# Six local-attention layers in one pipeline, the feed-forward cut into pieces beside the attention steps

## The chip, the cores and the metric

The kernel runs on one core of one Trainium2 chip. The metric is the device time of one execution in microseconds (us), the median of several runs; less is better. Engines are named as the profile names them: PE (matrix products, with PEld for its weight loads), DVE (vector), ACT (activation functions and copies), POOL (GpSimd), SP (the queue that issues every DMA here).

## The reference, cut to what matters

The input is 2 sequences of 1,024 rows of 128 numbers. Four blocks follow one another, each with a residual and a layer norm behind it: a WKV recurrence, a feed-forward in 4-bit blocks, a causal attention, and a stack of six layers of local attention with feed-forward. Only that stack is changed. Its core:

```python
for i in range(6):
    x = attn_layer(shift_tokens(x), Wqkv[i], q_scale[i], k_scale[i], Wo[i]) + x
    x = ffn_layer(shift_tokens(x), ln_g[i], ln_b[i], W1[i], b1[i], W2[i], b2[i]) + x

def attn_layer(x, Wqkv, qs, ksc, Wo):        # 16 heads of 64, windows of 32 rows
    q, k, v = split(x @ Wqkv, 3)
    q, k = l2norm(q) * qs, l2norm(k) * ksc   # per head
    q = q * cos * scale + rotate_half(q) * sin * scale
    k = k * cos / scale + rotate_half(k) * sin / scale
    return local_attention(q, k, v) @ Wo     # a window sees itself and the one before it

def ffn_layer(x, g, bln, W1, b1, W2, b2):    # 341 hidden columns
    a, gate = split((layernorm(x) * g + bln) @ W1 + b1, 2)
    return a * gelu(gate) @ W2 + b2
```

`shift_tokens` takes the upper 64 columns from the row above. So a tile of 128 rows needs the last rows of the tile before it in its own sequence, and nothing of later tiles.

## The kernel before, in words

`local_stage` holds the six layers. The two sequences are cut into 8 tiles each, 16 tiles per layer, taken in turn from the two sequences; tiles 2j and 2j+1 are a pair (the same rows of both sequences). Each engine has its own program, in order, and the programs meet at semaphores; nothing but the written order and these waits sets when work runs.

Each layer runs in two phases. In the attention phase a function `step(tm2, tm1, t, t1, t2, t3, t4)`, written once for each engine, does one stage of work for each of seven neighbouring tiles: ACT copies the input of tile t+4 (L1277), PE turns tile t+3 (L1045), tile t+2 is projected to Q and K and normalised, t+1 gets its K turned and its similarities, t gets its probabilities turned and mixed with the values, t-1 is turned, t-2 goes through the output projection. One step per tile, a loop of two steps for most of them. In the feed-forward phase, after the last step, each pair of tiles passes shift (L1114, L1115), moments and norm (L1566 to L1578), turning (L1120), two products with W1 (L1127), Gelu (L1421), gating (L1584), product with W2 (L1137) and residual (L1589). The next layer's first step waits for the residual of its tiles.

In a step, DVE does eight operations over 128x1024 numbers: sums of squares of Q and K (L1491, each with a floor, L1493), the norms applied to Q and K (L1498, from PSUM), the cosine parts of both (L1505, all operands in SBUF), maximum and subtraction for the softmax (L1511, L1513), its total (L1518), and the scaling of the mixed values (L1527). POOL does the sine parts of Q and K as two half-width products each (L987, after a tiny operation L985) and adds them to the cosine part (L992). ACT squares Q and K out of PSUM (L1293), makes the inverse norms (L1299, L1301), and copies every turned tile from PSUM to SBUF (K: L1328). The eight PSUM banks are shared: `sim_ps` (banks 0, 1) holds Q and then the similarities, `kv_ps` (2, 3) K and then the mixed values, `turn_ps` (4, 5) everything that is turned, `v_ps` (6) values, `small_ps` (7) the rest.

The weights lie once in SBUF. SP reloads them at the seam of two layers: Wqkv and the scales while the feed-forward runs, Wo after the last output projection, and the feed-forward's 13 pieces (L867 to L876) after the last product with W2. ACT's two function tables (L1349 for Exp and Ln, L1426 for Gelu) are loaded once per layer each.

Of the kernel before, what the change touches and what calls it, by code (L numbers as in the profile page):

```python
# [9 lines left out]
ALU = mybir.AluOpType  # L10
ACT = mybir.ActivationFunctionType
AX = mybir.AxisListType
# [812 lines left out]
class LocalFront:  # L825
# [5 lines left out]
    def __init__(self, nc, ctx, consts, mask, shift, rotary, Wqkv, q_scale, k_scale, Wo, ln_g, ln_b, W1, b1, W2, b2):  # L831
# [15 lines left out]
        self.wqkv_loaded, self.scale_loaded, self.wo_loaded, self.ffn_loaded, self.cleared = st.sems(  # L847
            "wqkv_loaded scale_loaded wo_loaded ffn_loaded cleared")

    def load_projections(self, sp, l):  # L850
        sp.dma_start(self.wqkv[:], self.dram[0][l]).then_inc(self.wqkv_loaded, 16)
# [26 lines left out]
    def load_first(self, sp):  # L878
# [4 lines left out]
        self.load_projections(sp, 0)  # L883
# [14 lines left out]
def local_stage(nc, psum, consts, front, xa, xb):  # L898
# [3 lines left out]
    with ExitStack() as ctx:  # L902
# [5 lines left out]
        wqkv_loaded, scale_loaded, wo_loaded, ffn_loaded = front.wqkv_loaded, front.scale_loaded, front.wo_loaded, front.ffn_loaded  # L908
# [3 lines left out]
        xs_t = st.sbuf("xs_t", [P, 2, WINDOW + P + 1])  # L912
# [6 lines left out]
        turned = st.sbuf("turned", [P, 2, INNER])  # L919
# [15 lines left out]
        xn_t = st.sbuf("xn_t", [P, 2 * P])  # L935

        in_pairs = lambda t: t[:].rearrange("p a n -> p (a n)")[:, 0:12 * P].rearrange("p (u i t) -> p u i t", u=2, i=3)
        gelu, hid_t = in_pairs(squares), in_pairs(turned)
# [10 lines left out]
        (shift_psum, stats_done, aggr_done, var_done, rstd_done, xn_done, xnt_psum, xnt_ready, gate_psum, gelu_done,  # L949
         hid_done, down_psum, ffn_added, xs_cleared, keys_cleared, ones_ready) = st.sems(  # L950
            "shift_psum stats_done aggr_done var_done rstd_done xn_done xnt_psum xnt_ready gate_psum gelu_done "
            "hid_done down_psum ffn_added xs_cleared keys_cleared ones_ready")
        flat = psum[:].rearrange("p b n -> p (b n)")
        sim_ps, kv_ps, turn_ps = flat[:, 0:1024], flat[:, 1024:2048], flat[:, 2048:3072]
        v_ps, small_ps = psum[:, 6, :], psum[:, 7, :]

# [3 lines left out]
        K, Q = 0, 1  # L960

        def tile(l, i, n):

            return n % 2, i + n // 2, l * NT + 2 * i + n

        AHEAD = (-2, -1, 0, 1, 2, 3, 4)


        up_banks = [[psum[:, i, :].rearrange("p (g t) -> p g t", g=2) for i in banks] for banks in ((0, 1, 6), (2, 3, 5))]
        down_ps = psum[:, 4, 0:2 * P]  # L970
        shift_bank = lambda first: v_ps[:, 0:DIM] if first else small_ps[:, 0:DIM]

        xnt_bank = lambda par, first: psum[:, 1, 0:2 * P] if first else up_banks[par][0].rearrange("p g t -> p (g t)")[:, 0:2 * P]
        last_wo_ps = psum[:, 5, :]
        HALF = HEAD_DIM // 2

        def rope(eng, t, which, done, sin, cos, roped_done):

            s, j, N = t
            tab = tables[:, 2 * (1 - which) + 1, j, :].rearrange("p (o d) -> p o d", o=1)  # L980
            eng.wait_ge(roped_done, N + 1)
            eng.wait_ge(done, N + 1)
            if eng is nc.gpsimd:

                eng.tensor_tensor(hold_p[:], consts.zero[:], consts.zero[:], ALU.add)  # L985
            for half in (0, HALF):
                eng.tensor_tensor(heads(turned[:, which, :])[:, :, half:half + HALF],  # L987
                                  heads(normed[:, which, s, :])[:, :, HALF - half:HEAD_DIM - half],
                                  tab[:, :, half:half + HALF].to_broadcast([P, HEADS, HALF]), ALU.mult).then_inc(sin, 1)
            eng.wait_ge(sin, 2 * N + 2)  # L990
            eng.wait_ge(cos, N + 2)
            eng.tensor_tensor(roped[:, which, s, :], roped[:, which, s, :], turned[:, which, :], ALU.add).then_inc(roped_done, 1)  # L992
# [750 lines left out]
```

## Time and profile before

| what | us |
|---|---|
| median of 3 runs | 2261.59 (2259.53 to 2264.48) |
| the profiled execution | 2277.25 |
| its span, first to last instruction | 2275.2 |
| PE busy in the span | 1915.9 (84%) |
| DVE busy | 1762.1 (77%) |
| ACT busy | 1294.4 (57%) |
| POOL busy | 1218.3 (54%) |

Busy times are sums over stages with different limits; matmuls are pipelined, and the distance between the starts of two groups of matmuls says more on PE than their busy time. In rows of the timeline the first column is the start in us from the span's start, the second the time from the start of the first to the end of the last instruction of the group, xN their count, and square brackets give the idle time ahead of the group and what ended it.

### The profile page before, as it was taken

What the parts mean: (1) busy time and instruction counts of PE and PEld (TensorE: products, weight loads), DVE (VectorE), ACT (ScalarE), POOL (GpSimd) and SP (SyncE); (2) the same over time, 40 slices, a digit from 0 to 9 for tenths busy, and PEclk for the clock granted to TensorE, in tenths of its full rate; (3) what the DMA queues carried; (4) which work ended last, traced back from release to release, by engine and by line L of the source; (5) the groups of instructions that cost most, each with busy time, mean ns of one, the idle gap of its engine ahead of it and who ended that gap; (6) DMA issues with size and microseconds to landing.
All of it is one profiled execution on the core that took longest, in us unless ns stands there. A gap on an engine that the chain in (4) does not pass through costs nothing. (4 is left out here: it accounts for less than half of the span.)

```text
span 2275.2 us, 52737 instructions
## 1 busy us (share of the span) xinstructions
PE 1915.9 (84%) x20373; PEld 1367.3 (60%) x20373; DVE 1762.1 (77%) x2501; ACT 1294.4 (57%) x2170; POOL 1218.3 (54%) x972
## 2 busy tenths in 40 slices
PE   3268599999699999699999699998699998699995
PEld 2145356668366668366667366667366676466675
DVE  7896579895489996589976589885688975789875
ACT  2133466764476764567763576763577753677652
POOL 2123566661576662576752667652676641766641
PEclk7598899999799999899999899999899999999998
DMA  0002022222122221122221122231122230122220
GB/s 24 10 0 77 17 57 69 60 67 65 27 60 71 56 73 57 29 74 55 74 59 56 43 58 73 56 75 48 35 69 62 65 92 23 43 68 64 65 55 19
DMA packets 92470, 122.13 MB, mean 54 GB/s; under 512 B 27500, under 2 KB 41776, under 8 KB 91568
## 3 DMA queue, kind: packets, MB, share of 16 engines
q1 hardware_dynamic: 92336, 120.24, 20.4%
q8 instruction: 97, 1.59, 0.3%
q14 instruction: 37, 0.30, 0.0%
HBM read 20.03 MB, written 1.05 MB: 9 GB/s over the span
## 5 line engine op out<-in xcount | busy, mean ns | idle before, releaser
L992 POOL TENSOR_TENSOR local_roped<-local_roped,local_turned 128x1024 f32<-128x1024 f32 x192 | 474.3, 2470 | 98.0 <-DVE local_roped L1505 87.1
L987 POOL TENSOR_TENSOR local_turned<-local_normed,local_tables 128x512 f32<-128x512 f32 x384 | 501.7, 1328 | 0.0
L1050 PE MATMUL psum<-front_wqkv,local_xs_t 128*128 128x512 f32 x768 | 383.3, 645 | 56.4 <-DVE local_probs L1513 51.8
L1505 DVE TENSOR_TENSOR local_roped<-local_normed,local_tables 128x1024 f32<-128x1024 f32 x192 | 388.6, 2024 | 6.8 <-DVE local_normed L1498 2.4
L985 POOL TENSOR_TENSOR local_hold_p<-all_zero 128x1 f32<-128x1 f32 x192 | 110.8, 577 | 477.6 <-DVE local_normed L1498 477.6
L1491 DVE TENSOR_REDUCE local_sums<-local_squares 128x16 f32<-128x1024 f32 x192 | 233.1, 1214 | 154.7 <-ACT local_squares L1293 154.7
L1498 DVE TENSOR_TENSOR local_normed<-psum,local_rnorm 128x1024 f32<-128x1024 f32 x192 | 233.8, 1218 | 75.8 <-ACT local_rnorm L1301 75.8
L1050 PEld LDWEIGHTS psum<-front_wqkv,local_xs_t 128*128 128x128 f32 x768 | 150.0, 206 | 233.5 <-issue 188.7
L1063 PE MATMUL psum<-all_ident,local_roped 128*128 128x128 f32 x1536 | 211.6, 282 | 93.1 <-POOL local_roped L992 93.1
L1063 PEld LDWEIGHTS psum<-all_ident,local_roped 128*128 128x128 f32 x1536 | 177.2, 144 | 167.8 <-POOL local_roped L992 88.6
L1293 ACT ACTIVATE local_squares<-psum 128x1024 f32<-128x1024 f32 x192 | 196.3, 1023 | 108.2 <-PE psum L1050 107.4
L1334 ACT ACTIVATE local_probs<-local_probs 128x1024 f32<-128x1024 f32 x96 | 101.5, 1058 | 225.3 <-DVE local_probs L1513 225.3
L1328 ACT COPY front_k_t<-psum 64x1024 f32<-64x1024 f32 x192 | 193.2, 1006 | 41.0 <-PE psum L1063 39.9
L1079 PEld LDWEIGHTS psum<-front_k_t,local_q_t 128*32 128x32 f32 x6144 | 156.0, 109 | 97.5 <-issue 86.8
L1079 PE MATMUL psum<-front_k_t,local_q_t 128*32 128x128 f32 x6144 | 207.5, 276 | 4.9 <-ACT front_k_t L1328 4.8
L1096 PE MATMUL psum<-front_v_span,local_probs_t 128*32 128x128 f32 x6144 | 202.9, 274 | 1.7 <-issue 1.7
L1058 PE MATMUL psum<-front_wqkv,local_xs_t 128*128 128x512 f32 x384 | 197.5, 596 | 3.0 <-ACT local_v_rows L1309 3.0
L1109 PE MATMUL psum<-front_wo,local_o_t 128*128 128x128 f32 x1536 | 190.9, 278 | 0.0
L1109 PEld LDWEIGHTS psum<-front_wo,local_o_t 128*128 128x128 f32 x1536 | 182.5, 194 | 1.7 <-issue 1.2
L1096 PEld LDWEIGHTS psum<-front_v_span,local_probs_t 128*32 128x32 f32 x6144 | 164.2, 110 | 17.2 <-issue 17.2
L1473 POOL TENSOR_TENSOR local_var_eps<-local_mean_var,all_eps 128x2 f32<-128x2 f32 x48 | 9.3, 194 | 274.7 <-DVE local_mean_var L1571 274.7
L1511 DVE TENSOR_REDUCE local_top<-psum 128x16 f32<-128x1024 f32 x96 | 116.6, 1214 | 40.0 <-PE psum L1079 40.0
(207 smaller groups left out, 3136.0 us busy)
## 6 DMA issues: line engine op xcount, KB each, us to landing
front_v_span<-local_v_rows SPq DMA_DIRECT2D x576, 128.0 KB, 2.4
front_v_span<-local_v_rows SPq DMA_DIRECT2D x360, 64.0 KB, 2.0
front_wqkv<-in_L_ffn_Wqkv SPq DMA_DIRECT2D x6, 1536.0 KB, 6.5
front_wo<-in_L_ffn_Wo SPq DMA_DIRECT2D x6, 512.0 KB, 3.8
front_w<-in_L_ffn_W SPq DMA_DIRECT2D x6, 341.0 KB
rwkv_xin<-in_L_attn_x SPq DMA_DIRECT2D x2, 512.0 KB, 3.8
all_rotary<-in_rotary SPq DMA_DIRECT2D x1, 1024.0 KB, 6.5
out<-final_y SPq DMA_DIRECT2D x2, 512.0 KB, 3.2
```

The lines of the kernel that those rows point to most:

```text
L987: eng.tensor_tensor(heads(turned[:, which, :])[:, :, half:half + HALF], heads(normed[:, which, s, :])[:, :, HALF - half:HEAD_DIM - half], ...
L992: eng.tensor_tensor(roped[:, which, s, :], roped[:, which, s, :], turned[:, which, :], ALU.add).then_inc(roped_done, 1)
L1050: mm = pe.matmul(dst[:, c:c + 512], xs_t[:, s, WINDOW:WINDOW + P], wqkv[:, part * INNER + c:part * INNER + c + 512], start=True, stop=True)
L1058: pe.matmul(v_ps, xs_t[:, s, WINDOW:WINDOW + P], v_w[:, e], start=True, stop=True).then_inc(v_psum, 1)
L1063: mm = pe.transpose(dst[:, c * P:(c + 1) * P], roped[:, which, s, c * P:(c + 1) * P], consts.ident[:])
L1079: mm = pe.matmul(sim_ps[rows, c * 2 * SPAN:(c + 1) * 2 * SPAN], q_t[:, c, rows], k_t[:, s, c, :, w * WINDOW:w * WINDOW + SPAN], start=Fals ...
L1096: mm = pe.matmul(kv_ps[rows, c * P:(c + 1) * P], probs_t[:, c, rows], v_span[:, s, w, :, c * HEAD_DIM:(c + 1) * HEAD_DIM], start=True, sto ...
L1109: mm = pe.matmul(dst[:, 0:DIM], o_t[:, c, :], wo[:, c, :], start=(c == 0), stop=(c == PAIRS - 1))
L1293: act.activation(squares[:, which, :], src, ACT.Square).then_inc(done, 1)
L1491: dve.tensor_reduce(sums[:, which, s, :], heads(squares[:, which, :]), AX.X, ALU.add).then_inc(summed, 1)
L1498: dve.tensor_tensor(heads(normed[:, which, s, :]), heads(src), by_head(rnorm[:, which, s, :]), ALU.mult).then_inc(done, 1)
L1505: dve.tensor_tensor(heads(roped[:, which, s, :]), heads(normed[:, which, s, :]), tab, ALU.mult).then_inc(cos, 1)
```

## The change: what it does

The two phases are gone. One `step` per engine now takes eleven neighbouring tiles, t-6 to t+4. The attention's stages stand at t-2 to t+4 as before, in another order within the step and with the Q projection and its square moved to the end of the step before. At every second step the pieces of one pair's feed-forward come in: shift, moments and norm at t-3 (even steps), turning at t-4 (odd), the last third of the W1 products with its Gelu at t-5 (even), the other two thirds with their Gelus, the W2 product and the residual at t-6 (odd). The tiles of all six layers form one sequence: the first tiles of layer l+1 enter the step while the last of layer l are still in it. Wqkv is reloaded in three parts, each when its last use in the layer is over; the 13 feed-forward pieces are still loaded after the layer's last W2 product, and ACT waits for them in the same step, ahead of the scaled copy of the next layer's first pair. The rotary tables of the next layer are made by POOL one tile at a time, one at every second step. ACT changes its table twice per pair. `gelu` now writes into `hid_t`, and the W1 products lie in banks 4, 5 and 6, so the values of the next tile wait for `hidden` of bank 6 and the turning of K for `hidden` of banks 4 and 5. Six steps of sixteen run in a loop of two, ten are written out, and the layers are a loop around them (on POOL all sixteen are written out).

```diff
+        def in_layer(eng, step, l):
+            with eng.Fori(0, 3) as i:
+                for u in range(2):
+                    step(*inside(l, i, BODY + u))
+        def looped(eng, step, begin):
+            stages(step, begin)
+            with eng.Fori(0, DEPTH - 1) as l:
+                in_layer(eng, step, l)
+                for k in range(BODY + 6, BODY + NT):
+                    step(*across(l, k))
...
             def _(sp):
+                    keep_values(Tile(l, 0, 22))
+                    sp.wait_ge(down_psum, TILES * l + TILES)
+                    front.load_ffn(sp, l + 1)
+                    move_values(Tile(l, 0, 22))
...
             def _(pe):
+                def step(m6, m5, m4, m3, m2, m1, t, p1, p2, p3, p4):
+                    if pair(m6):
+                        if p1:
+                            pe.wait_ge(qt_ready, p1.N + 1)
...
+                        up((0, 1), up_psum)
+                    if p1:
+                        if pair(m6):
+                            pe.wait_ge(hid_done, 3 * m6.M + 1)
+                        elif pair(m5):
+                            pe.wait_ge(xnt_ready, m5.M + 1)
...
+                        values(p1, 0)
+                    if m2:
...
+                        project_out(m2)
+                    if p1:
+                        pe.wait_ge(qt_ready, p1.N + 1)
+                        pe.wait_ge(k_roped, p1.N + 2)
+                        if pair(m6):
+                            pe.wait_ge(hid_done, 3 * m6.M + 3)
+                        turn_qk(p1, K, kt_psum)
+                    if p2:
...
+                        project(p2, 1, kv_ps, wk_loaded, k_psum)
+                    if p1:
+                        pe.wait_ge(v_ready, 2 * p1.N + 1)
+                        values(p1, 1)
...
+                        turn_mixed()
...
+                        onto_mask(p1)
+                    if pair(m4):
...
+                            mm = pe.transpose(v_ps[:, s * P:(s + 1) * P], xn[:, s, :], consts.ident[:])
...
+                        similarities(p1, lower)
...
+                        turn_probs(t)
+                    if pair(m3):
...
+                        pe.matmul(dst, consts.shift[:, 0, :], xb[:, :, m3.j + 1, DIM // 2:DIM], start=True, stop=False)
+                    if pair(m6):
+                        pe.wait_ge(hid_done, 3 * m6.M + 3)
...
+                        mm.then_inc(down_psum, 1)
+                    if p1:
+                        similarities(p1, upper)
...
+                        mix(t, lower)
...
+                        turn_qk(p2, Q, qt_psum)
+                    if t:
+                        mix(t, upper)
+                    if pair(m5):
+                        pe.wait_ge(xnt_ready, m5.M + 1)
...
+                        up((2,), up_psum)
+                    if p3:
+                        if p1:
+                            pe.wait_ge(sim_sub, p1.N + 1)
...
+                        project(p3, 0, sim_ps, wq_loaded, q_psum)
...
             def _(act):
+                    if pair(m6):
+                        gelu(m6, 0, 2 * m6.M + 2)
+                        gelu(m6, 1, 2 * m6.M + 2)
+                        act.preload_act_table_set("natural_log_exp_and_others")
...
+                    if pair(m4):
+                        if m4.at % NT == 1:
+                            act.wait_ge(ffn_loaded, FFN_LOADS * m4.l + FFN_LOADS)
...
+                    if pair(m5):
+                        act.preload_act_table(ACT.Gelu)
+                        act.wait_ge(ffn_added, TILES + m5.M)
+                        gelu(m5, 2, 2 * m5.M + 1)
+                    if p3:
+                        square(p3, Q, sim_ps, q_psum, q_sq)
...
             def _(pool):
+                    if p2:
+                        pool.wait_ge(tables_done, p2.M + 1)
+                        sines(p2, Q, q_normed, q_sin, k_roped, p2.N + 1)
+                        add(p2, Q, q_sin, q_cos, q_roped)
+                        sines(p2, K, k_normed, k_sin, q_roped, p2.N + 2)
+                    if pair(m3):
+                        pool.wait_ge(aggr_done, 2 * m3.M + 2)
...
+                    if p2:
+                        add(p2, K, k_sin, k_cos, k_roped)
...
             def _(dve):
+                    if m2:
...
+                    if p2:
+                        l2norm(p2, Q, sim_ps, q_rnorm, q_normed)
+                        dve.wait_ge(tables_done, p2.M + 1)
+                        cosine(p2, Q, q_normed, q_cos)
+                        square_sum(p2, K, k_sq, k_sum, k_floor)
+                    if t:
...
+                        dve.reciprocal(total[:, t.s, :], total[:, t.s, :]).then_inc(total_inv, 1)
+                    if p2:
+                        l2norm(p2, K, kv_ps, k_rnorm, k_normed)
+                    if pair(m6):
+                        dve.wait_ge(down_psum, m6.M + 1)
...
+                    if pair(m3):
+                        dve.wait_ge(shift_psum, m3.M + 1)
...
+                    if p1:
...
+                        dve.tensor_tensor(heads(probs[:, p1.s, :]), heads(sim_ps), by_head(top[:, p1.s, :]), ALU.subtract).then_inc(sim_sub, 1)
+                    if p2:
+                        cosine(p2, K, k_normed, k_cos)
+                    if pair(m3):
+                        dve.wait_ge(rstd_done, m3.M + 1)
...
+                            for half, src in enumerate((xb[:, s, m3.j + 1, 0:64], small_ps[:, s * 64:(s + 1) * 64])):
+                                dve.tensor_scalar(xn[:, s, half * 64:(half + 1) * 64], src, mean_var[:, s, 0:1], rstd[:, s:s + 1],
+                                                  ALU.subtract, ALU.mult).then_inc(xn_done, 1)
+                    if t:
...
+                        dve.tensor_tensor(heads(mixed[:]), heads(kv_ps), by_head(total[:, t.s, :]), ALU.mult).then_inc(mixed_done, 1)
+                    if pair(m5):
+                        hidden(m5, 2, 3 * m5.M + 1)
+                    if p3:
+                        square_sum(p3, Q, q_sq, q_sum, q_floor)
+                    if pair(m5):
+                        for i in range(2):
+                            hidden(m5, i, 3 * m5.M + i + 2)
```

## Rows read from the trace of the kernel before

**Rows 1.** Windows: us, then busy us (count) per engine, clock, DMA share, GB/s.

```profile
702.59:718.97 16.38, 15.67 (x191) 10.99 (x191) 14.97 (x15) 11.54 (x20) 11.01 (x9) 1.00 0.26 65
862.53:915.94 53.41, 49.81 (x380) 43.53 (x376) 34.66 (x128) 21.41 (x42) 12.05 (x20) 1.00 0.17 51
872.12:875.18 3.06, 3.06 (x20) 2.63 (x19) 1.93 (x11) 1.01 (x1) 0.89 (x2) 1.00 0.17 33
243.32:282.00 38.68, 20.27 (x113) 10.65 (x113) 20.11 (x21) 18.69 (x38) 25.38 (x19) 0.77 0.09 23
243.32:2254.42 2011.10, 1787.60 (x19776) 1278.09 (x19776) 1565.49 (x2073) 1223.45 (x2052) 1146.31 (x888) 0.97 0.22 57
```

**Rows 2.** Timeline of PE and PEld in one attention step.

```profile
702.59 3.70 PE L1050 MATMUL psum<-front_wqkv,local_xs_t 128*128 128x512 f32 x8 [0.66 <-DVE local_probs L1513]
706.12 1.02 PE L1058 MATMUL psum<-front_wqkv,local_xs_t 128*128 128x512 f32 x2
706.98 1.04 PE L1063 MATMUL psum<-all_ident,local_roped 128*128 128x128 f32 x8
707.86 1.95 PE L1109 MATMUL psum<-front_wo,local_o_t 128*128 128x128 f32 x16
...
718.98 0.69 PE L1050 MATMUL psum<-front_wqkv,local_xs_t 128*128 128x512 f32 x1 [0.72 <-DVE local_probs L1513]
...
710.19 0.86 PEld L1103 LDWEIGHTS psum<-all_ident,local_mixed 128*128 128x128 f32 x8 [0.45 <-ACT front_k_t L1328]
```

**Rows 3.** Timeline of PE in the feed-forward phase, one pair.

```profile
883.27 2.86 PE L1127 MATMUL psum<-local_xn_t,front_w 128*128 128x256 f32 x12 [0.21 <-ACT local_xn_t L1415]
885.97 1.50 PE L1137 MATMUL psum<-front_w,local_turned 128*128 128x128 f32 x12
```

**Rows 4.** Timeline of ACT: the copy of K, squares, one Gelu, a table load.

```profile
708.11 2.02 ACT L1328 COPY front_k_t<-psum 64x1024 f32<-64x1024 f32 x2 [0.32 <-PE psum L1063]
...
706.33 1.02 ACT L1293 ACTIVATE local_squares<-psum 128x1024 f32<-128x1024 f32 x1 [0.69 <-PE psum L1050]
...
912.91 0.46 ACT L1421 ACTIVATE local_squares<-psum,front_b_col 85x256 f32<-85x256 f32 x1
913.39 1.28 ACT L1349 ACT_TABLE_LOAD   x1
914.69 0.19 ACT L1351 COPY local_xs_t<-all_zero 128x2 f32<-128x2 f32 x1
```

**Rows 5.** Timeline of DVE in the same attention step.

```profile
708.97 1.21 DVE L1491 TENSOR_REDUCE local_sums<-local_squares 128x16 f32<-128x1024 f32 x1
710.21 0.43 DVE L1493 TENSOR_SCALAR local_sums<-local_sums 128x16 f32<-128x16 f32 x1
```

**Rows 6.** Timeline of POOL in the same attention step.

```profile
713.00 2.37 POOL L992 TENSOR_TENSOR local_roped<-local_roped,local_turned 128x1024 f32<-128x1024 f32 x1 [1.16 <-DVE local_roped L1505]
...
716.46 2.49 POOL L987 TENSOR_TENSOR local_turned<-local_normed,local_tables 128x512 f32<-128x512 f32 x2
```

**Rows 7.** Timeline at a layer's end: POOL makes tables, DVE the norms.

```profile
905.34 4.95 POOL L1455 TENSOR_TENSOR local_tables<-all_rotary,front_qk_scale 128x512 f32<-128x512 f32 x4
...
905.41 1.25 DVE L1578 TENSOR_SCALAR local_xn<-all_xb,local_mean_var,local_rstd 128x64 f32<-128x64 f32 x1
906.58 0.33 DVE L1578 TENSOR_SCALAR local_xn<-psum,local_mean_var,local_rstd 128x64 f32<-128x64 f32 x1
906.83 1.05 DVE L1578 TENSOR_SCALAR local_xn<-all_xb,local_mean_var,local_rstd 128x64 f32<-128x64 f32 x1
```

**Rows 8.** The seam of two layers: SP's first and last weight issue, a small DMA, PE.

```profile
916.12 0.34 SPq L867 DMA_DIRECT2D front_w<-in_L_ffn_W  x1
...
923.13 0.25 SPq L876 DMA_DIRECT2D front_w<-in_L_ffn_b  x1
...
rwkv_decay<-in_L_attn_time_decay SPq DMA_DIRECT2D x1, 0.5 KB, 3.0
...
919.51 0.47 PE L1045 MATMUL psum<-all_ident,local_xs 128*128 128x128 f32 x1 [3.57 <-issue]
```

More of the change, by code:

```diff
@@ L960, in local_stage @@
         K, Q = 0, 1
[L962 to L973, printed above, removed]
@@ L994, in steps, with __init__, inside @@
-        def steps(l, n):
-            return [tile(l, 0, n + d) if 0 <= n + d < NT else None for d in AHEAD]
+        FFN_LOADS = 16 * 13
+        HALF = HEAD_DIM // 2
+        class Tile:
+            def __init__(self, l, i, n):
+                self.s, self.at, self.l = n % 2, n, l
+                self.j, self.N, self.M = i + n // 2, l * NT + 2 * i + n, l * TILES + i + n // 2
+                self.odd = n % 2 == 1
+        FIRST, LAST = -6, 4
+        BODY = 6
+        def inside(l, i, k):
+            return [Tile(l, i, k + d) for d in range(FIRST, LAST + 1)]
@@ new lines, in across, with pair, stages @@
+        def across(l, k, until=2 * NT):
+            row = []
+            for n in range(k + FIRST, k + LAST + 1):
+                if n < 0 or n >= until:
+                    row.append(None)
+                elif n >= NT:
+                    t = Tile(l + 1, 0, n - NT)
+                    row.append(t)
+                else:
+                    row.append(Tile(l, 0, n))
+            return row
+        def pair(t):
+            return t if t and t.odd else None
+        def stages(step, begin):
+            for k in range(begin, BODY):
+                step(*across(0, k))
@@ new lines, in in_layer @@
+        def in_layer(eng, step, l):
[8 more added lines that the diff above has]
+                    step(*across(l, k))
+            in_layer(eng, step, DEPTH - 1)
+            for k in range(BODY + 6, BODY + NT):
+                step(*across(DEPTH - 1, k, NT))
@@ L1040, in _ @@
+                for n in range(7, NT):
+                    both(Tile(DEPTH - 1, 0, n))
             @block.tensor
             def _(pe):
[L1042 to L1048 removed]
+                lower, upper = range(PAIRS // 2), range(PAIRS // 2, PAIRS)
@@ new lines, in _, with next_table @@
+                for j in range(TILES):
+                    turn_table(j)
+                stages(step, -2)
+                with pool.Fori(0, DEPTH - 1) as l:
+                    def next_table(j):
+                        if j == 0:
+                            pool.wait_ge(scale_loaded, front.CONSTANTS + 96 * l + 192)
+                        turn_table(j)
+                    for k in range(BODY, BODY + NT):
+                        step(*across(l, k))
+                        if k % 2 == 1:
+                            next_table((k - BODY) // 2)
@@ L1477, in _ @@
+                in_layer(pool, step, DEPTH - 1)
+                for k in range(BODY + 6, BODY + NT):
+                    step(*across(DEPTH - 1, k, NT))
             @block.vector
```

788 lines of the change are left out of this document (292 added, 496 removed).

## The prediction

> **What bounds the kernel now.** I read the windows first. Of the 2275.2 us span, the six layers of `local_stage` take 2011.1 us, from 243.32 to 2254.42; nothing else is touched by the change [rows 1]. A layer is a start-up, sixteen attention steps and a feed-forward phase. In the window of one attention step, 16.38 us, PE is busy for 15.67 and DVE for 14.97, so two engines are nearly full and ACT and POOL are at two thirds. In the feed-forward phase, 53.4 us, DVE, ACT and POOL are busy for 34.7, 21.4 and 12.1 us, and in the start-up of the first layer, 38.7 us, PE is busy for half the time at 0.77 of its clock. These two stretches, some 75 us in a layer of 335 us, are what the change can fill.
>
> Second, the timeline of PE in the step gives the price of each piece by the distance between starts [rows 2]. Eight passes of the Q and K projections take 706.12 - 702.59 = 3.53 us, 1.77 us each; half of the values 0.86; eight turns of K 0.88, so 0.11 a pass; the sixteen passes of the output projection 16 x 0.11 = 1.76. The step has two waits, 0.72 us for DVE ahead of the projection and 0.45 us for ACT's copy of K at PEld. Without them a step is 16.38 - 0.72 - 0.45 = 15.2 us of PE work.
>
> Third, how DVE and POOL meet. At the layer's end POOL makes four tables, 1.24 us each, while DVE norms a tile. The two norms that read SBUF take 1.25 and 1.05 us, each until a POOL operation ends; the one between them that reads PSUM takes 0.33 [rows 7]. So an SBUF-to-SBUF operation of DVE and one of POOL go one after the other, whichever comes first. The floor of a sum shows the same, 0.43 us beside POOL's products [rows 5]. This decides the forecast below.
>
> **The change part by part.** *PE.* The same work is spread: per pair 12 passes with W1 in 885.97 - 883.27 = 2.70 us (0.225 each; eight are 1.80, four 0.90), the W2 product 12 x 0.11 = 1.3 (its row: 1.50 to the last end), two turns 0.2, four shift passes 0.44 [rows 2, 3]: 4.7 us. Two steps are then 2 x 15.2 + 4.7 = 35.1 us of PE, the floor for a pair.
>
> *DVE.* Its order is fixed, so I follow it through an even step from the end of the Q projection (time 0). PE runs values 0.86 and output projection 1.76, and 1.13 us from the first turn of K (706.98) ACT starts copying (708.11): 3.75. The copy takes 2.02, the square of K 1.02 [rows 4]; DVE sums the squares of K from 6.9 on. From there DVE has seven full-width operations, at the 1.24 us from 708.97 to 710.21 [rows 5] or a little less (sum of K squares, total, norm of K, maximum, subtraction, cosine of K, mixed values): 8.5 us. Small ones: floor and reciprocal 0.6, moments and norms 1.9 (third window of [rows 1]), one `hidden` 0.45 (nearest: the Gelu over the same 256 columns, 0.46 [rows 4]): 3.0. Two port waits. The cosine of K comes while POOL, after the sine of K (2.49 [rows 6]), makes the inverse deviation (0.89 for both its operations (third window of [rows 1])): 0.45. And the norms: DVE's first SBUF norm and POOL's addition for K wait for the same cosine, so the addition, 2.37 us [rows 6], runs between the first and the second SBUF norm and the second waits for it: 2.37 less the PSUM norm in between (0.33 [rows 7]), 2.1. It could be nothing if the norms came before the cosine, or 2.4; I take 2.1, as both are released by one event. DVE ends `hidden` of bank 6 at 6.9 + 8.5 + 3.0 + 0.45 + 2.1 = 21.0.
>
> PE meanwhile ends the even step at 15.2 + 0.44 + 0.90 = 16.5 and the odd step's eight W1 passes at 18.3, and then stands before `values`, which waits for that `hidden`: 2.7 us idle. Behind it PE does the rest of the odd step: 15.2 + 0.2 + 1.3 = 16.8 (rounded), to 37.8. There DVE keeps up: the waits of that half (the norm of K before mixing, the subtraction before the Q projection) come out 0.3 to 1.0 us ahead of PE, as PE began it late. So a pair takes 37.8 us, 18.9 a step, against 16.38 before, and the phases disappear.
>
> *ACT.* Two table loads a pair. The row: a load begins 0.02 us after the Gelu's end and the next operation 1.30 us after its start [rows 4]. In the even step ACT ends the exponential at 15.7, the table at 17.0, the Gelu at 17.5, while DVE is free for `hidden` only at 20.5: hidden, with 3.0 us to spare; without the port wait this cover shrinks to 0.5. The Trainium skill (ScalarE: Activation LUTs, What ACT_TABLE_LOAD costs) adds a drain of 1380 ns to the 1283 ns, 2.66 us a switch; the rows here show no such gap on either side. By that rule the Gelu would end at 18.9, still covered in my sum, but it would take some 0.9 us a pair off the gain of the first rival below.
>
> *POOL.* Sines, additions and a table a pair (half of 1.24 us, as it has 256 columns for 512) stay near 11.5 us a step of 18.9; its addition for K ends some 0.9 us before PE turns K.
>
> *The seam.* Parts of Wqkv and Wo are issued a step ahead of their use, some 17 us, more than the 10.3 us that all 13 feed-forward pieces take below: nothing, and what is queued behind them on SP, the moves of one tile's values, is due a step later. The feed-forward pieces are not covered. They are issued after the last W2 product, in the odd step in which ACT waits for them. SP needs 923.13 - 916.12 + 0.25 = 7.3 us to issue the 13, and a small one lands 3.0 us after its issue [rows 8]: 10.3 us. Queued behind ACT's wait are the copy of Q, the exponential and the square of Q; the copy of Q would have been due some 3.5 us later anyway, so PE loses about 6.5. The jump back to the loop's head costs PE 3.57 us in the trace [rows 8], about 3.5 here. 10 us a seam, five seams; bounds 3.5 (the weights hidden) and 14 (nothing absorbed).
>
> **The sum.** Fill as in the first layer, 39 us [rows 1]. 96 steps: four without feed-forward at 16.4, 66; two with a part of it, 34; 87 at 18.9, 1644; the last three, which lack tiles ahead, 40 (between 27 and 49). The drain of the last pair through its feed-forward, 22 (above 4.7, PE's passes alone, and below 37.8, two steps; one eighth of the phase's work with every wait exposed). Seams 50. Together 1895 for 2011.1: 116 us less. The profiled execution, 2277.25 (span 2275.2 and 2 around it), would be 2161; the median of the runs stands 15.7 below the profiled one, at 2261.59, so I say 2145.
>
> **The rivals.** *First, no port loss.* If the norms get through before POOL's addition, `hidden` is ready at 18.4, PE is the bound, and a pair takes 35.4: 43.5 pairs x 2.4 = 104 us more gain, 2041. For it: only one of the two waiters can be first, and the pause is not long. Against: rows 7, where DVE met every POOL operation. With the longer table switch, 2041 + 43.5 x 0.9 = 2080.
>
> *Second, slower.* The floor of the K sum, a 128x16 operation inside SBUF, comes at 8.1 in the even step, POOL's products end near 8.5 and its addition for Q, 2.37 us, starts at 8.6. If the cosine of Q loses the port first (products and cosine in turn, as DVE also has a register to compute for its new wait), the floor comes after the addition's start and waits for its end. Everything behind it, inverse norm, norm of K, moments, maximum, is 2.1 us later, and in the odd step, where 1.0 of it is covered, 1.3. A pair is then 41.2, and 43.5 x 3.4 = 148: 2293, slower by 1.4%. It decides from 116 / 43.5 = 2.7 us a pair on. For it: the two are 0.5 us apart. Against: in rows 5 the floor got in at the first gap between POOL's operations.
>
> *Third, the seams cost more.* ACT's wait holds the whole pipeline for the 10.3 us, the moves of values behind the 13 issues come late too, and the first steps run at the lower clock that the start-up shows (0.77): 25 us a seam instead of 10, 75 more, 2220. Against: a tile's values are due a full step later.
>
> **How the numbers follow.** Forecast 0.45, first rival 0.22, second 0.18, third 0.15. The forecast's own range, from the bounds of seams, drain and last steps and 0.5 us a pair, is 2105 to 2185. The range is 2035 to 2290: it takes in the first rival whole, the third, and the second's nearer half. Two runs of this kernel differ by up to 0.2%, so a smaller difference counts as none. Faster: the forecast, the first rival, and most of the third, 0.75; same 0.03; slower 0.22, the second rival and the third's tail.
>
> **What would show it.** Norms from SBUF (0.40 us in the mean before) at about 1.4, one of two waiting for POOL. PE idle ahead of `values` about 2.7 us once a pair, put down to `hidden`. Two steps 37.8 us apart, PE's clock full throughout. Five waits of ACT for the feed-forward's weights near 10 us. I am wrong if the pair is near 35 (then PE bounds it), above 40 (then look at the floor of K), or if the loss lies at the seams.

## The result, and the profile after

The kernel takes 2108.85 us (median; 2107.73 to 2111.14) against 2260.72 of the kernel before in the same runs: a ratio of 0.933 [0.931, 0.934], 152 us less. The forecast was 2145, 116 us less.

The page of the changed kernel:

```profile
PE 1869.6 (89%) x20373; PEld 1362.4 (65%) x20373; DVE 1665.7 (79%) x2496; ACT 1372.5 (65%) x2231; POOL 1209.0 (57%) x996
...
PE   4166689999999999998999998999998999999994
...
PEclk7598899999999999999999999999999999999998
```

(Line with x: busy us, share of the span, instructions. PEclk: the granted clock in forty slices.) PE is busy for 89% of the span where it was 84%, and from the sixth slice on every slice of PE but the last is at eight or nine tenths: no start-up and no feed-forward phase shows.

The timeline of PE in the changed kernel, each start of the product with W2, of which there is one a pair (first column the start, as in [rows 3]):

```profile
592.85 1.50 PE L1254 MATMUL psum<-front_w,local_hid_t 128*128 128x128 f32 x12
...
629.51 1.50 PE L1254 MATMUL psum<-front_w,local_hid_t 128*128 128x128 f32 x12
...
666.15 1.50 PE L1254 MATMUL psum<-front_w,local_hid_t 128*128 128x128 f32 x12
...
712.22 1.50 PE L1254 MATMUL psum<-front_w,local_hid_t 128*128 128x128 f32 x12
...
1877.96 1.50 PE L1254 MATMUL psum<-front_w,local_hid_t 128*128 128x128 f32 x12
...
1921.55 1.50 PE L1254 MATMUL psum<-front_w,local_hid_t 128*128 128x128 f32 x12
```

The distance of two starts is the time of a pair: 629.51 - 592.85 = 36.66 us, and up to 36.90 in the loop of two steps. Across a seam it is 712.22 - 666.15 = 46.07, 9.4 more. The five seams add 9.4, 8.7, 9.6, 9.4 and, at the last one (1921.55 - 1877.96 = 43.59), 6.9 us; 44.0 in all. The six layers now lie between 243.5 and 2086.0, 1842.5 us for 2011.1 [rows 1]; the forecast had 1895.

What ends the pair is seen in the timeline of DVE, POOL and PE over the half pair that the forecast followed (from the sum of the squares of K to `values`):

```profile
643.55 1.22 DVE L1454 TENSOR_REDUCE local_sums<-local_squares 128x16 f32<-128x1024 f32 x1 [1.02 <-ACT local_squares L1295]
...
644.81 0.27 DVE L1456 TENSOR_SCALAR local_sums<-local_sums 128x16 f32<-128x16 f32 x1
...
645.21 2.37 POOL L1409 TENSOR_TENSOR local_roped<-local_roped,local_turned 128x1024 f32<-128x1024 f32 x1 [0.16 <-POOL local_turned L1402]
...
650.59 0.71 POOL L1421 TENSOR_TENSOR local_rstd<-local_var_eps,all_mhalf 128x2 f32<-128x2 f32 x1
650.67 1.21 DVE L1466 TENSOR_TENSOR local_roped<-local_normed,local_tables 128x1024 f32<-128x1024 f32 x1
...
651.80 0.31 DVE L1517 TENSOR_SCALAR local_xn<-all_xb,local_mean_var,local_rstd 128x64 f32<-128x64 f32 x1
...
652.02 0.34 DVE L1517 TENSOR_SCALAR local_xn<-psum,local_mean_var,local_rstd 128x64 f32<-128x64 f32 x1
652.02 2.35 POOL L1409 TENSOR_TENSOR local_roped<-local_roped,local_turned 128x1024 f32<-128x1024 f32 x1 [0.73 <-DVE local_roped L1466]
...
652.28 2.15 DVE L1517 TENSOR_SCALAR local_xn<-all_xb,local_mean_var,local_rstd 128x64 f32<-128x64 f32 x1
...
655.73 0.47 DVE L1471 SCALAR_TENSOR_TENSOR local_hid_t<-psum,front_b_col,local_hid_t 85x256 f32<-85x256 f32 x1
...
656.26 1.13 PE L1098 MATMUL psum<-front_wqkv,local_xs_t 128*128 128x512 f32 x2 [0.98 <-DVE local_hid_t L1471]
```

POOL's addition for K (the row at 652.02), 2.35 us, starts between the first norm that reads SBUF (0.31 us) and the second, which takes 2.15; the PSUM norm between them, which overlaps the addition, takes 0.34. Behind it come the mixed values and `hidden` (L1471), and PE stands for 0.98 us before the values. The same meeting stood in [rows 7], at a layer's end. The waits of the whole execution (us in total, times, longest) put it so:

```profile
PE psum L1098 <- DVE local_hid_t L1471: 44.1, 44, 1.3
...
PE psum L1098 <- ACT local_xn_t L1360: 16.0, 5, 3.7
...
ACT local_xn_t L1360 <- DMA front_w<-in_L_ffn_b: 43.6, 5, 9.2
```

Once a pair PE waits for `hidden`, about 1.0 us (in all 44.1 us over 44 waits); five times ACT waits near 9 us for the feed-forward's weights, and PE behind it for up to 3.7.

### The profile page after: what moved, and what is told of

It reads as the page before. It is cut to its first block and busy times, and to the rows that moved or that the text cites. A ratio compares the mean times of both kernels' runs of the same rounds, so it can differ in the third digit from the quotient of the medians.

```text
span 2106.8 us, 52514 instructions
## 1 busy us (share of the span) xinstructions
PE 1869.6 (89%) x20373; PEld 1362.4 (65%) x20373; DVE 1665.7 (79%) x2496; ACT 1372.5 (65%) x2231; POOL 1209.0 (57%) x996
## 5 line engine op out<-in xcount | busy, mean ns | idle before, releaser
L1409 POOL TENSOR_TENSOR local_roped<-local_roped,local_turned 128x1024 f32<-128x1024 f32 x192 | 453.9, 2364 | 167.2 <-DVE local_roped L1466 152.1
L1400 POOL TENSOR_TENSOR local_hold_p<-all_zero 128x1 f32<-128x1 f32 x192 | 117.5, 612 | 491.1 <-DVE local_normed L1460 485.6
L1089 PE MATMUL psum<-front_wqkv,local_xs_t 128*128 128x512 f32 x768 | 370.8, 606 | 1.5 <-DVE local_probs L1508 0.8
L1098 PE MATMUL psum<-front_wqkv,local_xs_t 128*128 128x512 f32 x384 | 204.0, 613 | 64.3 <-DVE local_hid_t L1471 44.1
L1466 DVE TENSOR_TENSOR local_roped<-local_normed,local_tables 128x1024 f32<-128x1024 f32 x192 | 238.4, 1242 | 12.4 <-DVE local_normed L1460 4.2
L1370 ACT COPY local_q_t<-psum 128x1024 f32<-128x1024 f32 x96 | 97.2, 1013 | 193.5 <-PE psum L1102 193.5
L1144 PEld LDWEIGHTS psum<-front_wo,local_o_t 128*128 128x128 f32 x1536 | 191.4, 196 | 48.5 <-issue 45.6
L1102 PE MATMUL psum<-all_ident,local_roped 128*128 128x128 f32 x1536 | 206.2, 278 | 13.5 <-POOL local_roped L1409 13.5
L1089 PEld LDWEIGHTS psum<-front_wqkv,local_xs_t 128*128 128x128 f32 x768 | 135.9, 192 | 110.3 <-issue 104.2
L1102 PEld LDWEIGHTS psum<-all_ident,local_roped 128*128 128x128 f32 x1536 | 170.7, 142 | 35.5 <-issue 23.1
L1098 PEld LDWEIGHTS psum<-front_wqkv,local_xs_t 128*128 128x128 f32 x384 | 69.0, 191 | 155.6 <-issue 65.8
L1151 PE MATMUL psum<-local_xn_t,front_w 128*128 128x256 f32 (+1 forms) x576 | 142.5, 384 | 0.0
```

The costliest lines, as they stand in the source:

```text
L1089: mm = pe.matmul(dst[:, c:c + 512], xs_t[:, t.s, 0:P], wqkv[:, part * INNER + c:part * INNER + c + 512], start=True, stop=True)
L1098: pe.matmul(v_ps, xs_t[:, t.s, 0:P], v_w[:, e], start=True, stop=True).then_inc(v_psum, 1)
L1102: mm = pe.transpose(turn_ps[:, c * P:(c + 1) * P], roped[:, which, t.s, c * P:(c + 1) * P], consts.ident[:])
L1144: mm = pe.matmul(small_ps[:, 0:DIM], o_t[:, c, :], wo[:, c, :], start=(c == 0), stop=(c == PAIRS - 1))
L1409: pool.tensor_tensor(roped[:, which, t.s, :], roped[:, which, t.s, :], turned[:], ALU.add).then_inc(roped_done, 1)
L1466: dve.tensor_tensor(heads(roped[:, which, t.s, :]), heads(normed[:, which, t.s, :]), tab, ALU.mult).then_inc(cos, 1)
```

## The experiments

Each kernel is an edit of the changed kernel. Times are medians; ratios are to the kernel before as it ran beside each, where its median lay between 2264.75 and 2270.87 us, after 2260.72 beside the changed kernel. As that moved by 10 us, the distances between starts of the W2 product stand beside the smaller differences.

**The norms moved behind `hidden`.** On DVE the four norms of a pair no longer follow the cosine of K:

```diff
                     if p2:
                         cosine(p2, K, k_normed, k_cos)
-                    if pair(m3):
-                        dve.wait_ge(rstd_done, m3.M + 1)
...
                     if pair(m5):
                         hidden(m5, 2, 3 * m5.M + 1)
+                    if pair(m3):
+                        dve.wait_ge(rstd_done, m3.M + 1)
...
                     if p3:
                         square_sum(p3, Q, q_sq, q_sum, q_floor)
```

> The four norms of a pair (two read SBUF) stand behind the mixed values and the hidden of bank 6 on DVE, so POOL's addition for K runs beside operations that read PSUM. Theory (the second SBUF norm, 2.15 us, makes hidden late and PE's values wait): the wait of PE for hidden, 44.1 us over 44 pairs in the changed kernel, goes, a pair takes 35.4 to 35.8 instead of 36.7, the norms from SBUF come down from a mean of 1.17 us to below 0.5; time 2108.9 - 44 x 1.0 = 2065 (2055 to 2070). Rival (the Gelu behind the table load, or PE's own order, sets values): no change, 2105 to 2112.

Measured: 2054.85 us, ratio 0.907 [0.906, 0.909], 54 us less than the changed kernel and just below the range written. Its timeline at the same place, and two starts of the W2 product:

```profile
619.41 1.50 PE L1254 MATMUL psum<-front_w,local_hid_t 128*128 128x128 f32 x12
...
641.94 2.36 POOL L1409 TENSOR_TENSOR local_roped<-local_roped,local_turned 128x1024 f32<-128x1024 f32 x1 [0.71 <-DVE local_roped L1466]
...
643.58 0.48 DVE L1471 SCALAR_TENSOR_TENSOR local_hid_t<-psum,front_b_col,local_hid_t 85x256 f32<-85x256 f32 x1 [0.64 <-ACT local_hid_t L1314]
643.98 0.38 DVE L1524 TENSOR_SCALAR local_xn<-all_xb,local_mean_var,local_rstd 128x64 f32<-128x64 f32 x1
...
645.03 1.02 PE L1098 MATMUL psum<-front_wqkv,local_xs_t 128*128 128x512 f32 x2
...
654.83 1.50 PE L1254 MATMUL psum<-front_w,local_hid_t 128*128 128x128 f32 x12
```

The mixed values, which read PSUM, now run beside POOL's addition, and `hidden` waits for the Gelu instead (0.64 us), but PE's values start with no wait, and a norm from SBUF takes 0.38 us. A pair takes 654.83 - 619.41 = 35.42 us, 1.2 less where 1.0 was written. So the port cost 1.2 us a pair.

**POOL's addition cut short.** The other way to the same end, DVE's order untouched:

```diff
-                    pool.tensor_tensor(roped[:, which, t.s, :], roped[:, which, t.s, :], turned[:], ALU.add).then_inc(roped_done, 1)
+                    n = 64 if which == K else INNER
+                    pool.tensor_tensor(roped[:, which, t.s, 0:n], roped[:, which, t.s, 0:n], turned[:, 0:n], ALU.add).then_inc(roped_done, 1)
```

> POOL's addition for K and every head but the first is left out (64 of 1024 columns are added), so the rope of K is not whole. Theory (DVE's second SBUF norm waits for that addition's end): the norm falls from 2.15 to about 0.3 us with the order of DVE as it is, PE's wait for hidden goes, 2060 to 2070. Rival (the 2.15 us are the norm's own, by its shape or place): norms stay at 2 us and the time at 2105 to 2112.

Measured: 2050.27 us, 0.905 [0.903, 0.907]. The norms from SBUF in the changed kernel and in this one (count, min/median/max ns, first and last start):

```profile
L1517 DVE TENSOR_SCALAR local_xn<-all_xb,local_mean_var,local_rstd x96: 301/311/2158, 360.9 to 2076.4; 128x64 f32<-128x64 f32 x60, 128x64 f32 x36
```

```profile
L1518 DVE TENSOR_SCALAR local_xn<-all_xb,local_mean_var,local_rstd x96: 299/306/315, 358.8 to 2021.1; 128x64 f32<-128x64 f32 x60, 128x64 f32 x36
```

The longest of 96 takes 0.315 us for 2.158, and nothing but POOL's operation has changed. The theory holds; the norm has no length of 2 us of its own. The time is 10 us below the range, as a pair came down by 1.2 us (to 35.41) and not by 1.0, and as the last four pairs, with DVE's order untouched, take 4.6 us less than in the kernel above.

**No change of ACT's table.** Neither load of a pair is left, and the activation stays in the resident set:

```diff
-            act.activation(hid_t[0:n, i, :], up_banks[i][0:n, 1, :], ACT.Gelu, bias=b1_col[0:n, 3 + i:4 + i]).then_inc(gelu_done, 1)
+            act.activation(hid_t[0:n, i, :], up_banks[i][0:n, 1, :], ACT.Exp, bias=b1_col[0:n, 3 + i:4 + i]).then_inc(gelu_done, 1)
...
-                        act.preload_act_table_set("natural_log_exp_and_others")
...
-                        act.preload_act_table(ACT.Gelu)
```

> The Gelu is replaced by an exponential, whose table is the resident one, and both table loads of a pair are gone. Theory (the Gelu of bank 6 ends 2.1 us before DVE is free for hidden, so the switch to it is covered, and the switch back lies in a gap of ACT): no change, 2100 to 2112. Rival (a switch stands on the path, by 1.3 us or more a pair): 2108.9 - 46 x 1.0, 2050 to 2070.

Measured: 2107.71 us, 0.931 [0.929, 0.933], no change. The timeline of the three engines ahead of the values:

```profile
998.34 0.45 ACT L1314 ACTIVATE local_hid_t<-psum,front_b_col 85x256 f32<-85x256 f32 x1
...
1002.33 0.47 DVE L1469 SCALAR_TENSOR_TENSOR local_hid_t<-psum,front_b_col,local_hid_t 85x256 f32<-85x256 f32 x1
...
1002.85 1.12 PE L1098 MATMUL psum<-front_wqkv,local_xs_t 128*128 128x512 f32 x2 [1.30 <-DVE local_hid_t L1469]
```

The activation now ends 3.5 us ahead of `hidden`, and PE waits as before. Two loads of 1.28 us in each of 48 pairs, 123 us of ACT, cost nothing there. The Trainium skill (ScalarE: Activation LUTs, What ACT_TABLE_LOAD costs) counts a drain of 1380 ns beside the load; in the changed kernel a load starts at 1000.23 and the Gelu behind it at 1001.52, 1.29 us later, so this trace shows no such gap.

**The seam: the columns early.** ACT's wait at the seam was for 13 pieces, of which the scaling behind it needs two.

```diff
+    def load_cols(self, sp, l):
+        for col, vec in zip((self.g_col, self.b_col), self.dram[4:6]):
+            sp.dma_start(col[:], vec[l].rearrange("(p o) -> p o", o=1)).then_inc(self.cols_loaded, 16)
...
+                    keep_values(Tile(l, 0, 21))
+                    sp.wait_ge(xnt_ready, TILES * l + TILES)
+                    front.load_cols(sp, l + 1)
+                    move_values(Tile(l, 0, 21))
...
-                            act.wait_ge(ffn_loaded, FFN_LOADS * m4.l + FFN_LOADS)
+                            act.wait_ge(cols_loaded, 32 * m4.l + 32)
```

> The two columns of the feed-forward norm (gain and bias) get a semaphore of their own and are loaded a step earlier, as soon as the last tile's normalised rows are scaled; the other 11 pieces stay where they are, and ACT no longer waits for them ahead of the first scaling of a layer. Theory A (a seam of 8.8 us is two waits in a row: ACT for the weights, then ACT's copy of values for the move of the tile that stands behind the 13 weight issues and 8 moves on SP): only the first wait goes, the second one, 4.3 us, grows to about 10, and 0 to 2 us a seam are won, 2098 to 2109. Theory B (the weights' wait alone makes the seam): 2108.9 - 44, 2060 to 2072. Rival C (the jump to the loop's head makes 3.5 us of the seam): 2108.9 - 5 x 5.3, near 2082.

Measured: 2102.23 us, 0.929 [0.927, 0.930], 6.6 us less, 1.3 a seam, as theory A has it; the starts of the W2 product give 39.2 us for the five seams, for 44.0. First the seam in the changed kernel (SPq: what SP issues), then the same place in this one:

```profile
667.84 0.35 SPq L868 DMA_DIRECT2D front_w<-in_L_ffn_W  x1
...
674.73 0.25 SPq L877 DMA_DIRECT2D front_w<-in_L_ffn_b  x1
...
675.14 6.28 SPq L1038 DMA_DIRECT2D front_v_span<-local_v_rows  x8
676.29 0.56 ACT L1360 ACTIVATE local_xn_t<-psum,front_b_col,front_g_col 128x256 f32<-128x256 f32 x1 [8.93 <-DMA front_w<-in_L_ffn_b]
...
676.91 1.13 PE L1098 MATMUL psum<-front_wqkv,local_xs_t 128*128 128x512 f32 x2 [3.42 <-ACT local_xn_t L1360]
...
682.00 1.17 SPq L1029 DMA_DIRECT2D front_v_span<-local_v_rows  x2
...
684.63 0.58 ACT L1309 COPY local_v_rows<-psum 128x512 f32<-128x512 f32 x1 [4.30 <-DMA front_v_span<-local_v_rows]
...
685.27 1.12 PE L1098 MATMUL psum<-front_wqkv,local_xs_t 128*128 128x512 f32 x2 [1.22 <-ACT local_v_rows L1309]
```

```profile
673.09 1.12 PE L1105 MATMUL psum<-front_wqkv,local_xs_t 128*128 128x512 f32 x2 [1.99 <-issue]
...
678.43 1.17 SPq L1032 DMA_DIRECT2D front_v_span<-local_v_rows  x2
...
681.02 0.58 ACT L1316 COPY local_v_rows<-psum 128x512 f32<-128x512 f32 x1 [6.31 <-DMA front_v_span<-local_v_rows]
...
681.66 1.12 PE L1105 MATMUL psum<-front_wqkv,local_xs_t 128*128 128x512 f32 x2 [3.07 <-ACT local_v_rows L1316]
```

In the changed kernel ACT waits 8.93 us for the last piece and then, for the next copy of values, 4.30 for the two rows kept from the tile before (SP issues them at 682.00, behind 13 pieces and 8 moves). With the first wait gone the second is 6.31 us, not the 10 that theory A wrote, as SP now issues the kept rows at 678.43, still behind 11 pieces and 8 moves. One more thing comes into sight: 1.99 us in which PE waits for nothing that the profile shows. It lay under the weights' wait before.

**The seam: SP's order alone.** Moves and kept rows ahead of the pieces:

```diff
                     keep_values(Tile(l, 0, 22))
+                    move_values(Tile(l, 0, 22))
+                    keep_values(Tile(l, 0, 23))
                     sp.wait_ge(down_psum, TILES * l + TILES)
                     front.load_ffn(sp, l + 1)
-                    move_values(Tile(l, 0, 22))
```

> SP's order at the seam alone: the 8 moves of the values of tile 22 and the two kept rows of tile 23 go out ahead of the 13 feed-forward pieces; these then start some 5 us later, as the kept rows wait for the mixing of tile 21. Theory A (two waits, one behind the other): ACT's copy of values waits no more (4.3 us before), but its wait for the weights grows from 9 to about 14 us; PE stands 8 to 9 us there, a seam costs 9 to 11.5 as before or a little more, 2106 to 2121. Theory B (the weights' wait alone makes the seam): 5.4 us more at each of five seams, 2136.

Measured: 2137.69 us, 0.942 [0.939, 0.946], 28.8 us more, 5.8 a seam (by the starts of the W2 product 72.2 us for the five seams). That is B's number, outside A's range, though B's mechanism had failed with the columns alone. The rows of SP, ACT and PE at the seam:

```profile
672.47 1.50 SPq L868 DMA_DIRECT2D front_w<-in_L_ffn_W  x1
...
682.67 0.56 ACT L1362 ACTIVATE local_xn_t<-psum,front_b_col,front_g_col 128x256 f32<-128x256 f32 x1 [15.84 <-DMA front_w<-in_L_ffn_b]
...
683.28 2.07 PE L1100 MATMUL psum<-front_wqkv,local_xs_t 128*128 128x512 f32 x2 [10.33 <-ACT local_xn_t L1362]
...
692.95 0.60 PE L1109 MATMUL psum<-all_mask_b,all_ident_b 128*128 x2 [0.57 <-DVE local_normed L1462]
```

The pieces start 6.9 us after the W2 product's start (665.62) where it had been 1.7, and ACT waits 15.84 us for 8.93. The kept rows are no longer waited for, as A said, but nothing is won by that: PE now waits for DVE's norms (0.57 us, and 2.10 at 699.25) instead of for ACT's copies. A was right that there are two waits and wrong that they add up: they lie one over the other.

**The seam: both edits.** The last two diffs together.

> Both edits of the seam together: the two columns early, and the moves and kept rows of values ahead of the other 11 pieces. Theory A: both waits go, and what is left is the jump to the loop's head, 2.0 us of PE in the run with the columns alone; a seam of 2 to 2.5 us for 8.8, 2108.9 - 5 x 6.5 = 2076 (2070 to 2084). Rival: another wait of the same seam is next (the first steps of the layer at a lower clock, the tables, the 6 scale pieces), and the seam stays above 5 us: 2090 or more.

Measured: 2080.79 us, 0.918 [0.914, 0.921], 28 us less than the changed kernel. PE at the first seam, the starts of the W2 product around it, and around the last seam:

```profile
665.46 1.50 PE L1263 MATMUL psum<-front_w,local_hid_t 128*128 128x128 f32 x12
...
674.83 1.12 PE L1107 MATMUL psum<-front_wqkv,local_xs_t 128*128 128x512 f32 x2 [2.03 <-issue]
...
687.19 1.08 PE L1140 MATMUL psum<-front_v_span,local_probs_t 128*32 128x128 f32 x32 [1.10 <-DVE local_normed L1471]
...
705.97 1.50 PE L1263 MATMUL psum<-front_w,local_hid_t 128*128 128x128 f32 x12
...
1857.19 1.50 PE L1263 MATMUL psum<-front_w,local_hid_t 128*128 128x128 f32 x12
...
1893.86 1.50 PE L1263 MATMUL psum<-front_w,local_hid_t 128*128 128x128 f32 x12
```

The first seam costs 705.97 - 665.46 - 36.66 = 3.9 us, of which 2.03 are PE's wait with no releaser and 1.10 one for DVE's norm of K, and the last costs nothing (1893.86 - 1857.19 = 36.67). The last differs from the others in the program: behind it the program goes straight on, as the sixth layer stands after the loop, and behind the other four it jumps to the loop's head. The time is in the range written, though by other parts: four seams at 3.7 to 4.8 us for five at 2 to 2.5. Mended one at a time the two edits gave 6.6 us less and 28.8 more; together they gave 28 less.

**All three edits.** The norms as in the first diff, the seam as in the kernel above.

> The norms behind the mixed values and hidden (2054.9 alone) and both edits of the seam. If the two losses are independent: 2054.9 - 5 x 7, 2020 (2012 to 2030). If the seam's waits cover part of the pair's loss or the reverse, above 2035.

Measured: 2026.18 us, 0.894 [0.890, 0.897]. The losses are independent: 54 and 28 apart, 83 together.

**Less work for PE.** On top of the three edits:

```diff
-                            for i, (c, m) in enumerate(FFN1_CHUNKS):
+                            for i, (c, m) in enumerate(FFN1_CHUNKS[:2]):
...
-                                               start=(i == 0), stop=(i == 2))
+                                               start=(i == 0), stop=(i == 1))
```

> As the kernel with all three edits, and the third chunk of the product with W2 (85 rows and the bias) is left out: 4 passes of PE a pair, 0.11 us each. If PE is now what sets the pair of 35.4 us: 0.44 us a pair, 48 pairs, 18 to 21 us less than the kernel with all three. If DVE, ACT or a wait sets it: within 5 us of that kernel.

Measured: 2005.49 us, 20.7 less than with all three. Four passes of 0.11 us in 48 pairs are 21.1, and a pair takes 34.97 us for 35.42. Every pass taken from PE is seen in the time, so PE is the bound of the pair.

**The layers written out.** On top of the three edits, on every engine (SP's and POOL's loop in the same way):

```diff
-            with eng.Fori(0, DEPTH - 1) as l:
+            for l in range(DEPTH - 1):
                 in_layer(eng, step, l)
```

> The kernel with all three edits, and the loop over the first five layers written out on every engine (the loop of three rounds inside a layer stays). In that kernel four seams, each with a jump to the loop's head, take 3.6 to 4.2 us more than a pair, and the fifth, which has none, 0.0. Theory (the jump itself costs this): all five seams are near 0, 15.8 us less, 2026 - 16 = 2010 (2006 to 2015). Rival (the cost is that of instructions that come from memory, and code that is written out is fetched all the time): seams or steps get longer, 2024 or more.

Measured: 2013.42 us, 0.888 [0.886, 0.890], 12.8 less; the span falls from 2025.3 to 2009.7. The W2 product at what was the first seam:

```profile
655.46 1.50 PE L1263 MATMUL psum<-front_w,local_hid_t 128*128 128x128 f32 x12
...
690.87 1.50 PE L1263 MATMUL psum<-front_w,local_hid_t 128*128 128x128 f32 x12
```

690.87 - 655.46 = 35.41 us: the seam is gone, as are the other four, and the pairs take 35.3 to 35.5. The jump, with what it brought after it, cost it. In the kernel with all three edits, the branch itself stands in the profile of PE's sequencer (PEldq; count, min/median/max ns):

```profile
L1017 PEldq COMPARE_BRANCH  x5: 83/4044/4067, 660.9 to 1811.2; - x5
```

The branch at the end of the sixteen steps takes 3.9 to 4.1 us at the four seams where it is taken and 0.08 where it falls through; the register instructions of both loops are rows of their own, of 0.03 to 0.12 us, and the branch of the loop of two steps, where it is taken, 0.21 to 0.23. At the first seam it begins while earlier products still run, and 2.37 us of it show as PE's wait. The Trainium skill (Runtime: NRT & Kernel Launch, Instruction fetch mechanics) says that a taken branch to a target that the engine does not hold makes it fetch that code before it goes on, and that kernels prefer to be written out for this reason among others; the trace agrees, as the long and the short branch differ in how much code they jump over, and the pages count 132 and 63 packets on the two instruction queues with the loop and 123 and 53 without it. That the 4 us are the fetch is inferred from this; the computing of the loop's registers they are not, by the lengths of its rows. The loop of two steps inside a layer stayed, and its jumps cost nothing that the pairs show. This version leaves nothing out and beats both kernels, by 253 us (2266.31 beside it) and by 95.

## Why the prediction was near, and where it missed

The profiled execution was forecast at 2161 and took 2108.58, 52 us less. The parts, in the prediction's order:

- *PE's floor*, 35.1 us a pair: 35.41, seen once the rest was out of its way. The first rival's 35.4 is near it, though its own terms (18.4 and 16.8) add up to 35.2.
- *The first part of the even step*, 6.9 us from the values to the sum of K's squares: PE starts the values at 636.68, DVE the sum at 643.55, 6.87. (The terms written, 3.75, 2.02 and 1.02, add up to 6.8, so 0.1 of this is rounding.)
- *DVE from there to the end of `hidden`*, 14.1 us: **this term was mis-sized**; it is 656.20 - 643.55 = 12.65. The seven full-width operations take 8.19 for 8.5; floor and reciprocal 0.35 for 0.6; moments, norms and their port wait 3.64 for 4.0; `hidden` 0.47 for 0.45; and the wait of 0.45 that the cosine of K was to have behind POOL's inverse deviation is not there. Of 1.4 us the largest single piece is that wait, carried over from [rows 7] and [rows 5] to an operation of which no row had shown it.
- *The odd step behind the values*, 16.8: from 656.26 to the pair's end, 36.65 - (656.26 - 636.68) = 17.07. (The terms written add up to 16.7.)
- So *the pair* is 19.58 + 17.07 = 36.65 us for 37.8, and PE idles about 1.0 (0.6 to 1.3) ahead of the values instead of 2.7. Over 43 pairs that is 36.71 in the mean, 43.5 x 1.09 = 47 us of the 52.
- *The port wait*, 2.1: the second norm takes 2.15 for 0.31, and the norms from SBUF 1.17 in the mean for the 1.4 written. Right in place, size and cause, as the first two experiments show. Yet only 1.2 of it reached PE, since the rest of the chain was shorter.
- *ACT's tables*, covered with 3.0 us to spare: right, with 2.1 (the Gelu ends at 1001.99, `hidden` starts at 1004.11). With the norms out of the way, where 0.5 was to be left, `hidden` waits 0.64 for the Gelu, though PE does not wait.
- *The seams*, 50 us: 44.0. The 6.5 behind the weights are 6.9 at the seam without a jump (6.9 still with the columns early, 0.0 with both edits, so the two waits together); the jump, put at 3.5, adds 2.3 beside them in the mean, and 3.6 to 4.2 where nothing covers it (the branch itself takes 3.7 to 4.5 in this kernel). But what was held against the third rival, "a tile's values are due a full step later", failed: the rows kept from the tile before go out behind the same pieces and were due at once, ACT waited 4.30 us for them, and taking the weights' wait away alone gave 1.3 us a seam. That was this rival's mechanism; at its full size of 25 us a seam it did not come.
- "*PE's clock full throughout*" failed too. After the stop of 3.42 us at the seam the granted clock is 0.68 in the mean of some 4 us (its two levels are 1.2 and 2.4 GHz, so part of them ran at the lower one), and the sixteen passes of the output projection take 3.17 us for 1.95. The window (us; busy us and count of PE, PEld, DVE, ACT, POOL; clock; DMA share; GB/s):

```profile
676.90:681.00 4.10, 4.09 (x19) 3.62 (x20) 0.82 (x1) 3.43 (x5) 0.00 (x0) 0.68 0.55 139
```

- *Fill, first and last steps, drain*, 201 us and half a pair: 1842.5 - 1622.4 (from the first W2 product to the 44th) = 220, as forecast. By the starts of the values the parts came out near too: fill 39.0 for 39, the next six steps 63.2 and 33.7 for 66 and 34, the last steps and the drain 64.3 for 62.
- *The 15.7 us taken off at the end* were not the change's. The profiled run of before stood that far above its median, that of the changed kernel stands at its own (2108.58 and 2108.85). Two misses of opposite sign, 52 and 16, leave the 36 between 2145 and 2108.85; that they offset each other is luck.

The first rival (no port loss, 35.4 us a pair) did not come about; made to come about by the first experiment it gave 35.42 us a pair and 2054.9 us, against 2041 + 15.7 = 2056.7. The second (the floor of K late by 2.1) did not: in the even steps the floor waits for POOL's products and takes 0.27 to 0.42 us in most pairs and 0.9 at most, where the floors that meet nothing take 0.17. It got in ahead of POOL's addition for Q, by only some 0.13 us (644.81 + 0.27 against 645.21), in the order that the forecast had taken.

## What to carry to other kernels

Where one engine's program is a fixed order, ask of each short SBUF-to-SBUF operation of DVE which POOL operation is released by the same event, and put the short one behind work that reads PSUM: here a reordering of four small operations was worth 54 us of 2109. At a seam two waits can lie one over the other, so that mending either one gains little or loses, and both together gain all; look for the second wait before judging the first. A wait that is named as nothing at a loop's head can be the jump: compare a seam with the jump and one without, and read the time of the branch itself.

## What the runs showed of the hardware that was not expected

The cosine of K, with two inputs in SBUF, ran for its usual 1.21 us from 650.67 on while POOL's inverse deviation over 128x2 numbers stood in the profile from 650.59 to 651.30, and it began 1.14 us after the subtraction ahead of it, without a gap. The Trainium skill (SBUF — State Buffer, Who interferes with whom) has such a pair of operations exclude each other. This trace shows an exclusion for POOL's addition over 128x1024 (2.35 us), which held up a norm, and for POOL's operation over 128x1 (L1400), which takes 1.21 us from 641.38 on beside a cosine begun at 641.31 and 0.19 us at 647.71; it shows none for POOL's 0.71 us over 128x2, of which the profile may show more than the time in which it reads. The runs do not settle that.

Not every stop of PE is followed by the lower clock: after PE's 2.03 us at the seam of the kernel with both seam edits the output projection took its 1.95 us, at a granted clock of 1.00 (2.4 GHz); after 2.37 us in the kernel with all three it took 3.17, at a granted clock of 0.58 in the mean of those 3 us, most of them at 1.2 GHz.
